# The first inverse root of the third edge stage moved from GpSimd to ScalarE and VectorE

### Which function is being tuned?

```python
# third layer: x [50000, 128], 18750 or more edges, D = 128
agg = segment_sum(x[src], dst, n)
mean = agg / maximum(count, 1)[:, None]
f = gelu(mean @ W_l + b_l + x @ W_r)
f = (f - mean(f)) * rsqrt(var(f) + 1e-5) * gamma + beta   # the first norm, touched
y = f + x
x = (y - mean(y)) / sqrt(var(y) + 1e-5)                   # the second norm
```

### Which lines change?

In the third edge stage the inverse root of the first norm is no longer taken by GpSimd. ScalarE computes 4(v + eps) and its square root and the negative of the former; VectorE takes the reciprocal and one Newton step. With sums of squares in `mv` and an eps of 4 LN_EPS, the constants become 16 LN_EPS, for which two small tiles are added. VectorE's step starts with `carry`, ahead of `s2_ends` and `s2_y`.

```diff
@@ GpSimd
             def s2_step(at):
                 at(4, rsqrt(1, s2, 2, 1.0, LN_EPS / 4.0))
-                at(3, rsqrt(0, s2, 1, 4.0 / D, 4.0 * LN_EPS))
                 at(-1, gather_src(2, x2_table, seg[2]["agg"]))
@@ ScalarE
-            def deviation(n, s, m, mult):
+            def deviation(n, s, m, mult, eps=eps_4, neg_eps=neg_eps_4):
 
                 def stage(g, u, use):
                     act.wait_ge(*s[f"mv{m}"](g + 1))
                     reuse(act, s[f"rs{m}"], g)
-                    act.activation(vv[n][u][:, 1, :], mv[n][u][:, :, 1], ACT.Identity, bias=neg_eps_4[:, 0:1], scale=-4.0 * mult)
-                    act.activation(vv[n][u][:, 0, :], mv[n][u][:, :, 1], ACT.Sqrt, bias=eps_4[:, 0:1],
+                    act.activation(vv[n][u][:, 1, :], mv[n][u][:, :, 1], ACT.Identity, bias=neg_eps[:, 0:1], scale=-4.0 * mult)
+                    act.activation(vv[n][u][:, 0, :], mv[n][u][:, :, 1], ACT.Sqrt, bias=eps[:, 0:1],
                                    scale=4.0 * mult).then_inc(s[f"var{m}"].sem, 1)
@@ ScalarE
             def s2_step(at):
+                at(4, deviation(0, s2, 1, 4.0 / D, eps_16, neg_eps_16))
                 at(2, s2_gelu)
                 at(3, square_of(3, square2, s2["rows_mm"], s2["sq2"], s2["mv1"]))
@@ VectorE
+            scaled(dve.memset(eps_16[:, :], 16.0 * LN_EPS))
+            scaled(dve.memset(neg_eps_16[:, :], -16.0 * LN_EPS))
@@ VectorE
             def s2_step(at):
+                at(1, carry(2, [1], s2["l_mm"]))
                 at(5, s2_ends)
+                at(4, one_over(0, s2, 1))
                 at(4, s2_y)
-                at(1, carry(2, [1], s2["l_mm"]))
                 at(4, moments(1, bA2, s2, 2, s2["y"]))
                 at(5, s2_shift)
                 at(2, s2_xb)
```

More of the change, by code:

```diff
@@ L58 @@
 BN = 6
-SCALED = 27
+SCALED = 29
 SUMS = (G, 2 * G, G, G)
@@ L153, in build @@
         half_beta2 = sb("half_beta2", [P, D])
-        eps_4, neg_eps_4 = (sb(n, [P, 1]) for n in ("eps_4", "neg_eps_4"))
+        eps_4, neg_eps_4, eps_16, neg_eps_16 = (sb(n, [P, 1]) for n in ("eps_4", "neg_eps_4", "eps_16", "neg_eps_16"))
         center = sb("center", [P, P])
@@ L432, in build @@
         s1d = signals_by_buffer("w_in*16 x_in*16 x_st*16 moved_st=w_st*16", E)
-        s2 = signals("tr xt l_mm r_mm gelu rows_mm fg_mm sq2 mv1 var1 rs1 xb y st2 mv2 var2 rs2 ends=trs shift x", E)
+        s2 = signals("nw1=ni*3 tr xt l_mm r_mm gelu rows_mm fg_mm sq2 mv1 var1 rs1 xb y st2 mv2 var2 rs2 ends=trs shift x", E)
         s2d = signals_by_buffer("x_in*16 x_st*16", E)
```

### Where does the old version spend its time?

How to read it: one execution, slowest core, us unless ns; L and a number is a source line. 1 busy time by engine, 2 the same in 40 slices (tenths; PEclk the granted TensorE clock), 3 DMA queues, 4 the chain that set the end, 5 groups by cost and what they waited for, 6 DMA issues and landing times. The chain is left out here.

```text
span 3530.3 us, 65618 instructions
## 1 busy us (share of the span) xinstructions
PE 2702.8 (77%) x13416; PEld 1864.3 (53%) x13416; DVE 2427.1 (69%) x9690; ACT 1613.4 (46%) x3587; POOL 2489.8 (71%) x2957
## 2 busy tenths in 40 slices
PE   1699999999986777777756666567777599999996
PEld 0466666666654444444435555555555455555553
DVE  6699999999975556655637666656666466666665
ACT  0488888888873333333322221224444244444443
POOL 3588888888867777777755445548887476776764
PEclk9999999999995555555558888889999799999998
DMA  3343434344334444454435555545555223333331
GB/s 113 102 140 138 146 135 148 136 144 140 138 111 132 141 140 141 142 148 145 143 108 143 141 140 135 145 126 146 151 147 150 75 79 82 86 86 87 88 88 46
DMA packets 402132, 438.83 MB, mean 124 GB/s; under 512 B 99627, under 2 KB 257312, under 8 KB 402079
## 3 DMA queue, kind: packets, MB, share of 16 engines
q1 hardware_dynamic: 356959, 354.69, 32.8%
q0 software_dynamic: 43968, 83.05, 9.3%
q10 hardware_dynamic: 1152, 0.52, 0.1%
HBM read 237.28 MB, written 208.63 MB: 126 GB/s over the span
## 5 line engine op out<-in xcount | busy, mean ns | idle before, releaser
L749 POOL TENSOR_TENSOR rstd<-vv,neg_half 128x4 f32<-128x4 f32 x539 | 562.7, 1044 | 45.0
L790 POOL DMA_INDIRECT bA<-x_table,idx x392 | 381.5, 973 | 136.0 <-issue 103.3
L1788 DVE SCALAR_TENSOR_TENSOR sums<-mask,sums,ps 128x128 f32<-128x128 bf16 x980 | 309.3, 344 | 195.2 <-PE ps L1214 177.9
L936 ACT ACTIVATE square<-ps 128x512 f32<-128x512 f32 x294 | 177.4, 604 | 419.8 <-PE ps L1241 292.8
L790 POOL DMA_INDIRECT bW<-x_table,idx x196 | 194.2, 991 | 230.3 <-issue 196.6
L819 POOL DMA_INDIRECT out<-bF,scat x196 | 197.1, 1006 | 145.2 <-ACT bF L927 97.4
L1240 PE MATMUL ps<-w_center,sums 128*128 128x128 f32 x392 | 154.1, 496 | 187.2 <-DVE sums L1788 187.2
L1643 DVE TENSOR_REDUCE mv<-square 128x4 f32<-128x512 f32 x294 | 196.7, 669 | 121.2 <-ACT square L936 121.2
L819 POOL DMA_INDIRECT x_table<-bW,scat x196 | 195.5, 997 | 75.7 <-issue 58.8
L927 ACT ACTIVATE bF<-bA,shifts,rstd 128x128 f32<-128x128 f32 x196 | 80.7, 482 | 365.1 <-DVE shifts L1840 365.1
L1240 PEld LDWEIGHTS ps<-w_center,sums 128*128 128x128 f32 x392 | 97.1, 307 | 280.4 <-issue 229.5
(11 more groups left out here) (313 smaller groups left out, 8051.2 us busy)
## 6 DMA issues: line engine op xcount, KB each, us to landing
x_table<-bF SPq DMA_DIRECT2D x196, 256.0 KB, 2.0
x_table<-bW SPq DMA_DIRECT2D x98, 264.0 KB, 2.4
bA<-in_x SPq DMA_DIRECT2D x98, 256.0 KB
x_table<-bD SPq DMA_DIRECT2D x98, 256.0 KB, 2.7
out<-bO SPq DMA_DIRECT2D x98, 256.0 KB
mask<-goes_on_line SPq DMA_DIRECT2D x196, 128.0 KB
bS<-same_run SPq DMA_DIRECT2D x98, 256.0 KB
bC<-x_table SPq DMA_DIRECT2D x98, 256.0 KB
```

What stands on the lines that cost most here:

```text
L749: pool.tensor_tensor(rstd[n][u][:, 0, :], vv[n][u][:, 0, :], neg_half[:, 0:G], ALU.pow).then_inc(s[f"rs{m}"].sem, 1)
L790: pool.indirect_dma_start(out=buf[u][:, j, :], out_offset=None, in_=table_, in_offset=bass.IndirectOffsetOnAxis(ap=idx[u][:, col + j:col + ...
L936: act.activation(flat(target[u]), flat(ps[u][source]), ACT.Square).then_inc(done.sem, 1)
L1788: dve.scalar_tensor_tensor(sums[h][u][:, j, :], mask[u][:, j, :], before, ps[u][b][:, j, :], ALU.mult, ALU.add).then_inc(s["sums"].sem, 1)
```

### How long did it take before?

| what | value |
| --- | --- |
| profiled execution: own time, span | 3532.05 us, 3530.3 us |
| busy shares of the span: PE, DVE, ACT, POOL | 77%, 69%, 46%, 71% |
| third edge stage: first and last start of `root_end` (one for each of 49 groups) | 2385.0 and 2754.9 us, so 7.71 us a group |
| busy in 2500 to 2600 us (100 us): PE, DVE, ACT, POOL | 69.92, 64.49, 43.73, 81.86 us |
| granted clock in 2500 to 2600 us | 0.98 |
| third stage, ScalarE, mean of one: GELU, square, copy of `xt` | 671, 597, 583 ns |
| third stage, ScalarE: four scalings of one group into `bF` | 1.65 us |
| third stage, TensorE: `wr` then `wl` products of one group, from 2609.56 to 2611.54 us | 1.98 us |
| first edge stage: the four VectorE operations of one `one_over`, 1401.78 to 1402.54 us | 0.76 us |
| first edge stage, ScalarE: `vv` by Identity, by Sqrt (mean of one) | 300, 289 ns |

### What did the forecast say?

GpSimd was taken to bound the third edge stage; relieved, it would leave loops of 7.1 and 7.3 us. From 7.71 to about 7.35 us, 49 groups times 0.36 gain 17.6 us: 3514 us, range 3496 to 3532.

### Faster or slower?

Change in run time: +0.79%.

The change made the kernel slower: 3560.89 us (median of 5 runs, 3551.63 to 3566.39) against 3531.68 us before, ratio 1.0079 with a 95% interval of 1.0064 to 1.0094. The forecast was 3514 us.

A forecast was written before the change was run, and what follows sets the result against it.

The forecast's parts named there:

- What bounds the stage before: Third edge stage: GpSimd bounds it, 7.75 us between groups' first gathers, filled by four gathers and two inverse roots.
- the ScalarE loop: Third edge stage, from sums through shift, two table loads, GELU and products to next sums: 14.6 us for two groups.
- the gather loop: Third edge stage, two buffers: gather, sums, VectorE's carry, rows and moments, remaining root; 14.2 us with hand-overs, 7.1 a group.
- The early carry: Third edge stage, VectorE's step: carry first keeps the gather loop short; alone it would bring nothing.
- VectorE's own work: Third edge stage after the change: VectorE's work rises to 6.3 us a group, under the 7.3 us loop.
- The other side: Third edge stage: table loads make TensorE's products 0.9 us a group later; 8.0 us, 3546 us; slower by over 0.2%: 0.12.

### Why was the prediction wrong?

**What bounds the stage before: right.** The prediction said that GpSimd bounds the stage. It filled each group of 7.71 us with four gathers and two inverse roots. After the change it is busy for 64 instead of 82 of 100 us, and no longer on the chain of waits. Its time became free and the kernel gained nothing from it, as two other loops were as long: the ScalarE loop and the gather loop.

**The step that failed: the ScalarE loop, summed to 14.6 us for two groups.** The loop itself was named rightly (sums, VectorE's work to the shift, scaling, table load, Sqrt, table load, GELU, square, copy, two products, next sums), and the chain of waits after the change is that loop. It measured 17.4 us in the turn from 2598.7 to 2616.1 us, and 16.7 us in the mean (two groups of 8.34). The term that was mis-sized is TensorE's: the two products and the sums were taken as 3.2 us, their time at full clock, and took 5.4 us. (In the kernel before, no group of these products and 4 of 47 sums took over 1.4 us.) The added loads keep TensorE waiting 2.3 us for the copied rows, and the granted clock falls to half within that wait, ahead of the only TensorE work that the loop contains. The other 0.7 us lie between sums and shift (5.5 us instead of 4.8), in hand-overs.

**Main cause of the measured outcome.** ScalarE's two table loads of 1.28 us a group, and the half clock of TensorE that their wait brings, make the third edge stage 30 us longer (8.34 instead of 7.71 us a group). With Identity in place of Sqrt, so without the loads and with all other instructions, the group took 7.55 us and the kernel 1.0004 of the kernel before (0.9987 to 1.0021). With the loads kept and six spare matrix products a group filling TensorE's wait, the clock stayed at 1.00, the group took 7.56 us and the kernel 0.9986 (0.9969 to 1.0004). With both it was 7.51 us and 1.0003. Taking either away removes the whole loss, and the second adds nothing, so with VectorE's step starting with the carry the loads cost through the clock. The loop through them is then, by the estimate of 17.4 less 2.2 us for two groups, just as long as the gather loop, so a shorter gather loop would bring them out again.

**The second wrong term: the gather loop, summed to 7.1 us a group.** It measured 7.62 us in a kernel without loads at full clock. Gather to end of sums was 7.77 us (7.69 summed), but from there to the moments 5.5 us instead of 4.7, and the root that GpSimd keeps took 2.0 us instead of 1.46 with the hand-over to it. So the most that this change could have won is about 0.15 to 0.2 us a group, 7 to 10 us, and not 17.6 us. At this floor two of the three kernels measured no gain at all and the third at most 0.3%.

**The early carry: wrong.** This is the carry of the sums at the start of VectorE's step. It was said to shorten the gather loop and to bring nothing alone. Alone, with both roots on GpSimd, it made the kernel 1.0079 times as long (1.0057 to 1.0102). VectorE then waits for the sums with its other work behind that wait, groups come unevenly (most in 6 to 7 and 10 to 11 us by turns), and 17 of 45 sums ran at half clock instead of 4 of 47. That groups are uneven needn't cost by itself: with the early carry, the root moved and no loads, most came by turns in 6.2 to 7.4 and 7.7 to 9.2 us, and their mean was 7.55 us. With the carry late and the root moved the kernel took 1.0099 (1.0070 to 1.0128), through a loop of one group with one load in it and no TensorE: scaling, load, Sqrt, Newton step, rows, carry, moments, 8.49 us. The two halves don't add up (the whole change is at 1.0079 too), since each moves the limit to another loop. How the order's own cost splits between clock and wait is open: with the order alone and six spare products a group on TensorE the kernel was still at 1.0054 (1.0036 to 1.0072).

**VectorE's own work: over-estimated, without effect.** It was put at 6.3 us a group. The busy time before, 64.49 us in 100, is 5.0 us a group, and with 0.76 us for the Newton step 5.7 us; after the change it was 5.5 us (66.42 us in 100, 8.34 us a group).

**The other side.** The strongest way to a slower kernel was given as the loads delaying the products by 0.9 us a group, with 8.0 us a group and 3546 us. Added to the 7.3 us of the ScalarE loop, 0.9 us would have been 8.2 us. The place was right, the mechanism (clock) was missing, and the chance of 0.12 was far too low for it: the loop through the two loads had been summed to within about 5% of the old limit.

The Trainium skill (ScalarE: Activation LUTs, section "Table sets: the hidden batching unit") lists sqrt and gelu in different sets and says to batch calls by set. The trace agrees: two loads in each group, 1.28 us each.

### What carries over to other kernels?

When a change puts waiting time in front of matrix products, price these products at half clock too, and look whether they stand in a loop: in the trace before, these products never ran slow. When work leaves the busiest engine, sum up the loops that go round several engines before counting its free time as gain, with measured distances between instructions rather than durations; each hand-over that was left out here came back as 0.1 to 0.3 us. A reordering that rides along needs a run of its own.

### What did the runs show of the hardware?

GpSimd's tiny `L747` (128x4) takes 0.19 us, or 0.54 us when it starts while VectorE runs the `bD` addition of two tiles; it then ends with that addition. In the kernel after, from 2410 to 2720 us, 35 of 36 started so and took 0.54 us in the mean; in the kernel before 77 of 79 started outside of it and took 0.20 us. Kernel after:

```profile
2604.09 0.68 DVE L1925 TENSOR_TENSOR bD<-bC,half_beta 128x512 f32<-128x512 f32 x1
...
2604.29 0.54 POOL L747 TENSOR_SCALAR vv<-mv 128x4 f32<-128x4 f32 x1 [2.62 <-DVE mv L1637]
```

The Trainium skill (SBUF — State Buffer, section "SBUF: two separate sides") gives a cause: a VectorE operation with two SBUF inputs and a GpSimd operation that reads SBUF exclude each other for a whole instruction. The trace agrees, 0.35 us a time, and once GpSimd was no longer late it met that addition nearly always.

TensorE's clock fell to half with no idle gap above 2.3 us in the stretch: in the kernel after it fell in the second of two gaps of 1.47 and 2.29 us with 0.66 us of transposes between them. In the kernel before, gaps of nearly the same length ended both ways. Behind one of 1.84 us the centred rows took up to 1.91 us, behind one of 1.87 us they kept their 1.06 us. So the length of the last gap doesn't tell alone what the clock does. Kernel before:

```profile
2418.74 1.16 PE L1214 MATMUL ps<-bS,bA 128*128 128x128 f32 x8 [1.84 <-DMA bA<-x_table,idx]
...
2420.99 1.91 PE L1097 MATMUL ps<-center_gamma,gel 128*128 128x128 f32 x8
...
2597.77 1.15 PE L1214 MATMUL ps<-bS,bA 128*128 128x128 f32 x8 [1.87 <-DMA bA<-x_table,idx]
2598.76 1.06 PE L1097 MATMUL ps<-center,gel 128*128 128x128 f32 x8
```
